# Graph convolution with two layer norms: squares and the sum of beta*W2 added by VectorE instead of GpSimd

**Profiler page.** How to read it: one execution, slowest core, us unless ns; L and a number is a source line. 1 busy time by engine, 2 the same in 40 slices (tenths; PEclk the granted TensorE clock), 3 DMA queues, 4 the chain that set the end, 5 groups by cost and what they waited for, 6 DMA issues and landing times.

```text
span 248.3 us, 3876 instructions; the slowest of 8 cores (244.7 to 248.3 us)
## 1 busy us (share of the span) xinstructions
PE 224.5 (90%) x1065; PEld 183.5 (74%) x1065; DVE 191.1 (77%) x365; ACT 114.0 (46%) x188; POOL 93.4 (38%) x87
## 2 busy tenths in 40 slices
PE   7559998949699999999999999997999999979991
PEld 7458886638488888867888888885888888858880
DVE  3516999999899859997666569995965467985982
ACT  2157995952132578650121587730213688600221
POOL 1034253996011246663101337851010359511023
PEclk9959999999999999999999999999999999999997
DMA  3995601600000000835000003100000004000012
GB/s 52 269 318 147 191 1 42 160 12 0 1 1 3 0 0 2 262 121 167 2 3 0 1 3 132 39 0 0 3 1 0 3 0 169 0 0 4 1 71 99
DMA packets 10213, 14.15 MB, mean 57 GB/s; under 512 B 848, under 2 KB 4944, under 8 KB 10192
## 3 DMA queue, kind: packets, MB, share of 16 engines
q1 hardware_dynamic: 10192, 13.91, 18.6%
HBM read 9.71 MB, written 4.19 MB: 56 GB/s over the span
## 4 chain that ended last, share of the span: by engine, by line
PE 50%; DVE 23%; issue 16%; DMA 4%; ACT 3%; POOL 1%; SPq 1%; DVEq 0%; POOLq 0%; ACTq 0%
PE p_main L443 8%; PE p_main L444 8%; PE p_main L445 8%; DVE rl L814 6%; PE p_at L309 5%; PE p_main L317 5%; PE p_main L318 5%; PE p_main L322 5%; DVE sums L705 4%; DMA t_sb<-w1t 4%; DVE w2l L671 2%; ACT rr L537 2%; DVE blocks L719 1%; PE p_agg L401 1%; PE p_agg L404 1%
## 5 line engine op out<-in xcount | busy, mean ns | idle before, releaser
L317 PE MATMUL p_main<-ath,w1h 128*128 128x512 f32 x128 | 51.5, 402 | 1.0 <-ACT rr L537 1.0
L443 PE MATMUL p_main<-w2h,rh 128*128 128x512 f32 x120 | 48.7, 406 | 3.1 <-DVE rl L814 2.5
L942 POOL TENSOR_TENSOR sums<-sums,rq 128x512 f32<-128x512 f32 x24 | 43.0, 1790 | 22.5 <-ACT rq L541 21.9
L318 PE MATMUL p_main<-ath,w1l 128*128 128x512 f32 x128 | 50.7, 396 | 0.0
L322 PE MATMUL p_main<-atl,w1h 128*128 128x512 f32 x128 | 49.9, 395 | 0.0
L445 PE MATMUL p_main<-w2h,rl 128*128 128x512 f32 x120 | 47.3, 395 | 0.0
L444 PE MATMUL p_main<-w2l,rh 128*128 128x512 f32 x120 | 47.3, 394 | 0.0
L814 DVE TENSOR_TENSOR rl<-rr,rh 128x512 fp32r<-128x512 f32 x32 | 29.8, 932 | 12.5 <-ACT rr L537 12.5
L913 POOL TENSOR_TENSOR small<-small,neghalf 128x1 f32<-128x1 f32 x16 | 11.6, 728 | 65.3 <-DVE small L786 65.3
L443 PEld LDWEIGHTS p_main<-w2h,rh 128*128 128x128 f32 x120 | 22.6, 188 | 9.1 <-issue 4.4
L317 PEld LDWEIGHTS p_main<-ath,w1h 128*128 128x128 f32 x128 | 24.4, 190 | 6.6 <-issue 1.2
(11 more groups left out here) (116 smaller groups left out, 340.1 us busy)
## 6 DMA issues: line engine op xcount, KB each, us to landing
x_sb<-x SPq DMA_DIRECT2D x4, 1024.0 KB, 7.5
out<-t_sb SPq DMA_DIRECT2D x3, 1024.0 KB, 4.4
adjt_sb<-adjt SPq DMA_DIRECT2D x8, 128.0 KB, 4.5
t_sb<-w1t SPq DMA_DIRECT2D x2, 512.0 KB, 11.3
resid<-w1t SPq DMA_DIRECT2D x2, 512.0 KB, 12.6
x_sb<-w2t SPq DMA_DIRECT2D x1, 1024.0 KB, 9.4
t_sb<-w2t SPq DMA_DIRECT2D x1, 1024.0 KB, 7.5
out<-t_sb SPq DMA_DIRECT2D x4, 256.0 KB, 2.0
```

The costliest lines, as they stand in the source:

```text
L317: pe.matmul(p_main[ht % MAIN][:], w1h[:, dt, cols], ath[:, dt], start=dt == 0, stop=False)
L318: pe.matmul(p_main[ht % MAIN][:], w1l[:, dt, cols], ath[:, dt], start=False, stop=False)
L443: pe.matmul(acc, rh[:, ht, rows], w2h[:, ht, piece.cols], start=ht == 0, stop=False)
L942: pool.tensor_tensor(sums[:, 1], sums[:, 1], rq[:, ht % RS], ALU.add).then_inc(sumsq_steps, 1)
```

**Timings so far.**

| | us |
|---|---|
| median of 3 timed runs | 249.37 (249.31 to 249.89) |
| profiled execution, first to last instruction, slowest core | 248.3 (cores 244.7 to 248.3) |
| TensorE matmul busy | 224.5 (90%) |
| VectorE busy | 191.1 (77%) |
| ScalarE busy | 114.0 (46%) |
| GpSimd busy | 93.4 (38%) |
| `rl`, VectorE, line 814, 32 of them | 29.8, mean 0.932 each |
| `sums` of `rr`, VectorE, line 705, 24 of them | 20.7, mean 0.861 each |
| `sums` of `rq`, GpSimd, line 942, 24 of them | 43.0, mean 1.790 each |

**Reference program.**

```python
def hypergraph_conv(x, adj, W, b):
    H = (adj != 0).astype(x.dtype)
    w = adj.reshape(N, -1)[:, :C]                # the first row of adj
    xw = jnp.einsum('ncd,hd->nch', x, W)
    Dn = jnp.einsum('nce,ne->nc', H, w)
    Dn = jnp.where(Dn > 0, 1.0 / Dn, 0.0)
    Be = H.sum(axis=1)
    Be = jnp.where(Be > 0, 1.0 / Be, 0.0)
    m = Be[:, :, None] * jnp.einsum('nce,nch->neh', H, xw)
    return Dn[:, :, None] * jnp.einsum('nce,neh->nch', H, m) + b

h = jax.nn.relu(hypergraph_conv(x, adj, W1, b1))     # [128, 128, 1024]
h = layer_norm(h, gamma, beta)                       # over the 1024
y = hypergraph_conv(h, adj, W2, b2) + x              # [128, 128, 512]
out = layer_norm(y + x)                              # over the 512, no scale
```

**Change tried.** The squares are added by VectorE (`add_square`), one tile behind the sum of `rr`. The sum of beta*W2 is made by VectorE straight from the staged W2 (`add_beta`), four tiles between the hidden tiles and four behind the block sums; ScalarE no longer scales by beta. GpSimd keeps `gtl` and the steps with powers. All eight additions of `rr` now stand in the loop in batch 0 too.

```diff
             # ScalarE
-            def scale_by_beta(ht):
-                if ht > 1:
-                    act.wait_ge(beta_steps, max(ht - 2, 1))
-                act.activation(beta_tile[ht % 2], w2_stage[ht], ACT.Copy, scale=betac[:, ht:ht + 1])\
-                   .then_inc(beta_scaled, 1)
...
-                    if first and ht in (3, 4):
-                        scale_by_beta(ht - 1)
-                    elif first and ht < HT - 1:
-                        split_w2(ht + 3 if ht < 3 else ht + 1)
+                    if first and ht < HT - 3:
+                        split_w2(ht + 3)
...
             # VectorE
+            def add_beta(ht):
+                dve.wait_ge(w2_loaded[ht // (HT // 2)], 16)
+                if ht == 0:
+                    dve.tensor_scalar(beta_sum, w2_stage[ht], betac[:, ht:ht + 1], None, ALU.mult)\
+                       .then_inc(beta_steps, 1)
+                else:
+                    dve.wait_ge(beta_steps, ht)
+                    dve.scalar_tensor_tensor(beta_sum, w2_stage[ht], betac[:, ht:ht + 1], beta_sum,
+                                             ALU.mult, ALU.add).then_inc(beta_steps, 1)
...
+            def add_square(b, ht):
+                if ht > 0:
+                    dve.wait_ge(q_ready, HT * b + ht + 1)
+                if ht == 1:
+                    dve.tensor_tensor(sums[:, 1], rq[:, 0], rq[:, 1], ALU.add).then_inc(sumsq_steps, 1)
+                elif ht > 1:
+                    dve.wait_ge(sumsq_steps, SUM_STEPS * b + ht - 1)
+                    dve.tensor_tensor(sums[:, 1], sums[:, 1], rq[:, ht % RS], ALU.add).then_inc(sumsq_steps, 1)
...
+            beta_after = (0, 1, 3, 4)
...
-                    if not first or ht < HT - 3:
-                        add_tile(b, ht)
+                    add_tile(b, ht)
+                    if ht > 1:
+                        add_square(b, ht - 1)
...
+                        if ht in beta_after:
+                            add_beta(beta_after.index(ht))
...
+                transpose_sums(b, 0)
+                add_square(b, HT - 1)
+                sum_blocks(b, 0)
+                transpose_sums(b, 1)
                 if first:
-
-                    add_tile(b, HT - 3)
                     add_gamma(HT // 2)
-                    add_tile(b, HT - 2)
-                    transpose_sums(b, 1)
-                    add_tile(b, HT - 1)
-                    sum_blocks(b, 1)
-                    transpose_sums(b, 0)
-                    add_gamma(HT // 2 + 1)
-                    sum_blocks(b, 0)
-                    for ht in range(HT // 2 + 2, HT):
+                sum_blocks(b, 1)
+                if first:
+                    for ht in range(HT // 2 + 1, HT):
                         add_gamma(ht)
-                else:
-                    for i in range(2):
-                        transpose_sums(b, i)
-                        sum_blocks(b, i)
+                    for ht in range(HT // 2, HT):
+                        add_beta(ht)
                 first_norm(b)
...
             # GpSimd
             def body(b, first, last_batch):
-                if first:
-                    add_beta(1)
-                for ht in range(1, HT):
-                    pool.wait_ge(q_ready, HT * b + ht + 1)
-                    if ht == 1:
-                        pool.tensor_tensor(sums[:, 1], rq[:, 0], rq[:, 1], ALU.add).then_inc(sumsq_steps, 1)
-                    else:
-                        pool.wait_ge(sumsq_steps, SUM_STEPS * b + ht - 1)
-                        pool.tensor_tensor(sums[:, 1], sums[:, 1], rq[:, ht % RS], ALU.add).then_inc(sumsq_steps, 1)
-                    if ht == 2 and not first:
-                        root2(b - 1, GB - 1)
-                    if ht == 3:
-                        pool.wait_ge(gth_ready, b + 1)
-                        pool.tensor_tensor(gtl[:], gt[:], gth[:].bitcast(F32), ALU.subtract).then_inc(gtl_ready, 1)
-                    if first and ht in (4, 5):
-                        add_beta(ht - 2)
-                if first:
-                    for ht in range(HT // 2, HT):
-                        add_beta(ht)
+                if not first:
+                    root2(b - 1, GB - 1)
+                pool.wait_ge(gth_ready, b + 1)
+                pool.tensor_tensor(gtl[:], gt[:], gth[:].bitcast(F32), ALU.subtract).then_inc(gtl_ready, 1)
```

More of the change, by code:

```diff
@@ L145, in adj_resnorm_kernel @@
         w2_stage = [half[:, i] for half in w2_halves for i in range(HT // 2)]
-        beta_tile = [ys[:, i] for i in range(2)]
         gamma_sum, beta_sum = shift_y[:], wbb[:]
@@ L165, in adj_resnorm_kernel @@
             sem(n) for n in ("ones_r_ready", "sum_high_ready", "sum_low_ready"))
-        beta_scaled, beta_steps, w2beta_done, wbb_ready = (
-            sem(n) for n in ("beta_scaled", "beta_steps", "w2beta_done", "wbb_ready"))
+        beta_steps, w2beta_done, wbb_ready = (sem(n) for n in ("beta_steps", "w2beta_done", "wbb_ready"))
         s_done, gt_done, at_done = (sem(n) for n in ("s_done", "gt_done", "at_done"))
@@ L230, in load_x @@
                     sp.wait_ge(gamma_steps, HT // 2)
-                    sp.wait_ge(beta_scaled, HT // 2)
+                    sp.wait_ge(beta_steps, HT // 2)
                 elif b > 1:
@@ L563, in _ @@
             split_w2(2)
-            scale_by_beta(0)
-            scale_by_beta(1)
             def body(b, first, last_batch):
@@ L584, in body @@
                 if first:
-                    for ht in range(HT // 2, HT):
-                        scale_by_beta(ht)
                     split_at(b + 1, 0)
@@ L590, in body @@
                     act.activation(sum_high[0], gamma_sum, ACT.Copy).then_inc(sum_high_ready, 1)
-                    act.wait_ge(beta_steps, HT - 1)
+                    act.wait_ge(beta_steps, HT)
                     act.activation(sum_high[1], beta_sum, ACT.Copy).then_inc(sum_high_ready, 1)
@@ L917, in root2 @@
                                    ALU.mult, ALU.mult).then_inc(bias2_ready, 1)
[L919 to L924, removed]
             for i in (0, 2):
```

**Estimate beforehand.** VectorE, stretched by GpSimd's additions, was taken to set TensorE's few waits in the hidden stages. Gains of 1 us (batch 0), 0.3 (batches 1 and 2), 1 (batch 3) and 0.3 (transposed operator) made 2.6: 249.4 to 246.8 us, range 244.3 to 249.4.

**After the run.** New time over old: 0.9828, so faster.

The changed kernel takes 245.5 us, median of 4 runs (244.84 to 245.75), where the kernel before took 249.5 us. The ratio is 0.9828, 95% interval 0.9808 to 0.9849: 1.7% faster, which is 4.3 us by the ratio and 4.0 us between the medians. The prediction was 246.8 us. In some executions, whatever the kernel, the cores of one die show a lower clock and the time is some per cent longer; all medians and ratios here leave those out.

The account below looks back on a forecast made before the run.

Parts of the forecast that it names:

- Operations of 1.7 us are operations of 0.64 us held up by GpSimd: Hidden stage: VectorE's 128x512 operations take 1.74 to 1.77 us beside GpSimd's additions, 0.64 us without; 1.1 us extra each.
- Batch 0 gains 1 us: Batch 0: about ten stretched operations give back 11 us, 15 new VectorE operations cost about 10 us; gain 1 us.
- Batches 1 and 2 gain 0.3 us together, batch 3 gains 1 us: Batches 1, 2: about 5 us back, 4.5 us added, gain 0.3 us; batch 3: idle VectorE takes early squares, 1 us.
- The transposed operator's waits give 0.3 us: Waits for the transposed operator: claimed to get shorter, giving 0.3 us.
- 8.4 us is the most that a lighter VectorE could give back: Hidden stages: TensorE's waits for block sums, rl, w2l and a weight sum's low part, 8.4 us, cap the gain there.
- The weight sums come behind seven gamma and beta steps: Batch 0: VectorE is the limit up to the weight sums, now behind seven gamma and beta steps; no separate size given.
- The slower end, 256 us, if only half of each stretch came back: VectorE over 5 us longer in batch 0, 2 us in each later batch; about 256 us; slower had chance 0.11.

**Why the prediction was right, and which of its steps missed.**

The main cause of the 4.0 us gained: an addition on GpSimd keeps VectorE from its own two-input operations, and VectorE is the engine that TensorE waits for in the hidden stages. With 28 additions put back on GpSimd as work that nobody waits for, the changed kernel went from 245.5 to 264.4 us, and VectorE's busy time grew by 19.1 us; with as many fills of a tile in their place, which only write, it took 247.6 us. With GpSimd's additions cut to 16 of 512 columns, the kernel before went from 249.0 to 235.0 us. With ScalarE's eight scalings put back alone, the changed kernel kept its time (245.2 us). Moving an addition to VectorE costs it 0.6 to 0.7 us and takes away a stretch of 1.1 us where there was one. Not every addition meets an operation of VectorE: the 35 narrowed ones took 24.7 us off VectorE's busy time (191.1 to 166.4 us), 0.7 us each, hardly more than the price, and so the gain of the move is small.

Point by point:

- *Operations of 1.7 us are operations of 0.64 us held up by GpSimd.* Right. `rl`, the low part of a hidden tile, fell from a mean of 932 to 695 ns. The Trainium skill, "SBUF — State Buffer", section "Who interferes with whom", states that a VectorE instruction with two SBUF inputs contends with a GpSimd instruction that reads SBUF, and not with one that only writes it. The runs agree: with the 28 additions put back on GpSimd `rl` took 899 ns, with fills in their place 686 ns.
- *Batch 0 gains 1 us.* This step was mis-sized: from the first hidden matmul to the second weight sum batch 0 went from 50.7 to 48.4 us, a gain of 2.3 us. The sum had 11 us back and 10 us to pay. The price was right: seven squares at a spacing of 0.6 us, four beta steps between the tiles at 0.4 to 0.66 us and four behind them in 3.31 us are 9.8 us. The stretches between 28.9 us and the weight sums were also right, 10.9 us on core 0 without those of the operator's operations. But another 1.0 us lay ahead of the first hidden tile, where the sum had not looked: 11.9 less 9.8 us are 2.1 us. There, ahead of the tile, three steps of the gamma sum ran beside GpSimd's first beta addition, and took 3.40 us before and 2.44 us after. The first rows are of the kernel before, core 0 (VectorE, then GpSimd), the last of the changed one, core 7:

```profile
25.60 3.40 DVE L681 SCALAR_TENSOR_TENSOR shift_y<-x_sb,gammac,shift_y 128x512 f32<-128x512 f32 x3
```

```profile
27.17 1.28 POOL L924 TENSOR_TENSOR wbb<-ys 128x512 f32<-128x512 f32 x1 [3.51 <-ACT ys L526]
```

```profile
24.07 2.44 DVE L666 SCALAR_TENSOR_TENSOR shift_y<-x_sb,gammac,shift_y 128x512 f32<-128x512 f32 x3
```

- *Batches 1 and 2 gain 0.3 us together, batch 3 gains 1 us.* This came near: they gained 0.6 and 1.3 us. With the squares moved alone the kernel has all of this.
- *The transposed operator's waits give 0.3 us.* Wrong: TensorE's waits for it went from 1.5 to 1.7 us. In VectorE's order squares and beta steps now stand ahead of the operator's scaling, which is the likely reason; with the squares moved alone these waits were 2.1 to 2.3 us.
- *8.4 us is the most that a lighter VectorE could give back.* Wrong: with narrow additions on GpSimd 14.0 us came back. The 8.4 us were four rows of TensorE's waits on one core, and the largest, 4.9 us for the block sums, was 1.9 to 5.1 us by core; the same list also had 1.5 us for the transposed operator and 1.0 us behind ScalarE. And listed waits look short, since each is counted from the modelled end of the matmul before (0.39 us long at a spacing of 0.23 us): in batch 1 the list has only 0.5 us, but with narrow additions that stage is 1.4 us shorter.
- *The weight sums come behind seven gamma and beta steps.* Said, but not priced. TensorE's wait for them grew from 0.4 to 2.6 us. On three of eight cores, the slowest among them, the granted clock then fell from 2.4 to 1.2 GHz for 3.4 us, and their batch 1 took 47.3 to 47.6 us instead of 46.1 us. With beta moved alone this cost outweighs the gain: the wait was 2.4 us, the clock fell on six of eight cores, their batch 1 took 47.1 to 48.3 us against 46.7 us on the two others, and the kernel was 0.4% slower than before (ratio 1.0038, 1.0015 to 1.0061).
- *The slower end, 256 us, if only half of each stretch came back.* It did not happen: VectorE's additions and `rl` are at 0.68 to 0.70 us.

The 246.8 us were 1.3 us too many, as much as batch 0 gained beyond its 1 us; what the transposes did not give, the other batches did.

**What to carry to other kernels.**

An elementwise operation given to GpSimd is not free for VectorE: compare VectorE's durations of one instruction with and without GpSimd at work, and count each stretch (here 0.85 to 1.1 us) against the price of doing the operation on VectorE (here 0.6 to 0.7 us). Where VectorE sets the pace the move pays, but little: here 4 of the 14 us that came back when GpSimd's additions were narrow. Count the stretches over the whole program, also ahead of the stage that the change is about, and price what the moved work now stands in front of.

**What the runs showed of the hardware.**

At the end of batch 0 in the kernel before, where both engines had work without a gap, they took turns, one instruction each: VectorE's starts lie 1.67 to 1.70 us apart, and GpSimd's four additions take 6.80 us. It is not so everywhere: in batch 0 of the changed kernel `gtl` took 2.61 us, where it had taken 1.29 us before, and VectorE's additions beside it, at 32.55 and 33.15 us on core 7, kept their 0.68 us.

Fills on GpSimd did not hold up VectorE's two-input operations: the 121 operations of VectorE on `rl` and `sums` that ran beside one took 0.68 to 0.69 us, and the fills kept their 0.51 to 0.55 us.

The clock fall behind a wait is not the same on all cores. Two cores of the changed kernel, each with a wait of 2.6 us, TensorE by stretches of 2 us (the stretch, its length, busy us, matmuls, granted clock, DMA share and GB/s); core 7 first, then core 0:

```profile
62.00:64.00 2.00, 0.12 (x1) 1.00 0.00 0
64.00:66.00 2.00, 2.00 (x6) 0.69 0.00 0
66.00:68.00 2.00, 2.00 (x6) 0.50 0.00 0
```

```profile
62.00:64.00 2.00, 0.06 (x1) 1.00 0.00 0
64.00:66.00 2.00, 1.38 (x6) 1.00 0.00 0
66.00:68.00 2.00, 2.00 (x10) 1.00 0.00 0
```

From 66 to 68 us core 7 does 6 matmuls and core 0 does 10. What decides between them stays open.
